# A graph kernel on one core: gathering each chunk of edges once, into a ring of 16 slots

## The chip, the cores and the metric

The kernel runs on one core of a Trainium2 chip. The metric is device time in microseconds, from start to end of one execution. The engines are PE (matmul), DVE (vector), ACT (scalar), POOL (GpSimd, which issues the gathers here) and SP (which issues plain DMAs).

## What is computed

A graph network over 12,500 nodes of 128 values and 200,000 edges. `dst` is sorted; `src` is random. Cut to what matters:

```python
dst = minimum((12500 * uniform(200000) ** 2.0).astype(int32), 99999)   # then sorted, src alike
h = relu(layernorm(x))
for l in (1, 2):                                   # two attention layers, 4 heads of 32
    q, k, v = h @ Wq + bq, h @ Wk + bk, h @ Wv + bv
    e = edge_weight @ We
    alpha = (q[dst] * (k[src] + e)).sum(per head) / sqrt(32)
    w = softmax of alpha over the edges of each dst
    h = segment_sum((v[src] + e) * w, dst) + h @ Ws + bs
x1 = x + h
h = relu(layernorm(x1))
m = tensor_product(h[src], edge_attr_9, w0..w4)    # messages
out = x1 + segment_sum(m, dst) / sqrt(10)
```

## The kernel before, in words

**Chunks, steps, groups.** Edges are cut into NT = 521 chunks of 384 (C = 3 tiles of P = 128). Nodes are cut into 98 blocks of 128. Since `dst` is sorted, a chunk belongs to one block or to a few neighbours, and a *step* is one pair of chunk and block: 521 + 97 = 618 steps. In a step, edges of other blocks get a one-hot row of zeros. Steps are run in groups of NCH = 8; there are G = 78 groups, so 624 steps in an attention pass and 618 in the message pass, which stops early. All loops run over pairs of groups (16 steps), with the first two and last groups written out.

**Preparation** (`step_tables`, lines 155 to 362) finds each step's chunk and block, gathers the rows of src, dst, weight and attributes by step, transposes them and stores them to DRAM by step (`slot_src`, `slot_dloc`, `slot_ew`, `slot_coef`), with the block's column for three widths in `chunk_block`.

**Node phases** (`node_phase`) make q in SBUF and the k,v table in DRAM; they are not touched.

**Attention pass** (`attention_pass`, line 728, run twice). SP loads each group's src indices, local dst, weights and block columns (line 854) once buffers come free (waits at lines 875 to 887). POOL gathers k and v rows of each step, three indirect DMAs of 128 rows (line 905), into two buffers of 8 steps; it waits at line 899 until the step two groups earlier has been weighted. On DVE a step is: the product of k and q (line 1081, which waits for the gather, for PE's q rows and for the previous reduce, line 1077), one register load for the block's column (line 1104), three one-hots for the step after next (line 1071), the weighted values of the step 13 earlier (line 1099), the reduce of the product (line 1087) and the add of PE's sums to the table (line 1114). Between these stand the pieces of the softmax maximum, one chain per group (lines 1127 to 1215). LAG = 5 sets the 13 steps: 8 of a group and 5 more. PE loads a register for the q rows (line 930).

**Message pass** (`message_pass`, line 1278). POOL gathers h rows (line 1370), again into two buffers of 8 steps. Per step ACT makes three `apart` tiles (line 1396), scales the gathered rows (lines 1401 and 1404) and finishes the one-hots (line 1407); DVE makes three products (line 1459), one more (line 1464), two sums (lines 1474 and 1478) and the add to the table (line 1442), with one register load (line 1434); PE sums over edges (line 1422). SP loads indices, local dst, coefficients and columns (lines 1344 to 1354).

POOL's gather of a step, before:

```python
for r in range(C):
    s = q * T + ch * C + r
    pool.indirect_dma_start(
        out=kv[:, s, :], out_offset=None, in_=kv_d,
        in_offset=bass.IndirectOffsetOnAxis(ap=idx[:, s:s + 1], axis=0)).then_inc(S["kv"][q][ch], 16)
```

Of the kernel before, what the change touches and what calls it, by code (L numbers as in the profile page):

```python
# [21 lines left out]
ALU = mybir.AluOpType  # L22
# [8 lines left out]
H = 4  # L31
# [5 lines left out]
QW = 136  # L37
OW = 136
MW = 352
NCOEF = 13  # L40
BIG = 1e38
# [5 lines left out]
CLAMPED = "the block numbers are clamped to 0 .. blocks - 1 where they are made"  # L47


def ceil_div(a, b):  # L50
    return (a + b - 1) // b


def sizes(n_nodes, n_edges):

    nb = ceil_div(n_nodes, P)
    nt = ceil_div(n_edges, C * P)
    groups = ceil_div(nt + nb - 1, NCH)
    groups += groups % 2
    return nb + nb % 2, nt, groups, ceil_div(groups * NCH, P)  # L60

# [43 lines left out]
def build(nc, x_p, src_t, dst_t, dlast, ew_t, attr_t, weights, out):  # L105
# [5 lines left out]
    assert n_rows == NBE * P and src_t.shape[0] == NT + 1 and G >= 6 and NBE >= 4  # L111
# [4 lines left out]
    idx_d = scratch("slot_src", (P, SP), I32)  # L116
    dl_d = scratch("slot_dloc", (P, SP), F32)
    ew_d = scratch("slot_ew", (P, SP), F32)
    coef_d = scratch("slot_coef", (P, SP, NCOEF), F32)
    brow_d = scratch("chunk_block", (3, NBLK * P), I32)  # L120
# [5 lines left out]
    with ExitStack() as top:  # L126
# [6 lines left out]
        iota_i = top.enter_context(nc.sbuf_tensor("iota_i", [P, P], I32))  # L133
# [21 lines left out]
def step_tables(nc, sem, env):  # L155
# [4 lines left out]
    ident, ident_b, iota_b, iota_i = env["ident"], env["ident_b"], env["iota_b"], env["iota_i"]  # L160
# [5 lines left out]
    with ExitStack() as c:  # L166
        def sb(name, shape, dt=F32):
            return c.enter_context(nc.sbuf_tensor(name, shape, dt))

        last_i = sb("last_i", [P, NT], I32)  # L170
# [13 lines left out]
        b_s = sb("b_s", [P, 3, NBLK])  # L184
        b_rows = sb("b_rows", [NBLK, 3, P], I32)
        rows_s = sb("rows_s", [P, 2, R], I32)
# [3 lines left out]
        rows_sf = sb("rows_sf", [P, R])  # L190
        rows_df = sb("rows_df", [P, R])
        rows_dl = sb("rows_dl", [P, R])
        o_src = sb("o_src", [P, 2, P, C], I32)
        o_dl = sb("o_dl", [P, 2, P, C])
        o_w = sb("o_w", [P, 2, P, C])
# [7 lines left out]
        bt = sem("pre_bt"); br = sem("pre_br"); bout = sem("pre_bout")  # L203
# [5 lines left out]
        T_READY = 10 + NBLK  # L209
        B_READY = 14 + NBLK  # L210
# [9 lines left out]
        def _(pool):  # L220
# [8 lines left out]
            for k in range(NBLK):  # L229
# [3 lines left out]
                for buf, tab in ((rows_s, "src_t"), (rows_d, "dst_t"), (rows_w, "ew_t"), (rows_a, "attr_t")):  # L233
# [5 lines left out]
        def _(sp):  # L239
            sp.dma_start(last_i[:, :], env["dlast"].partition_broadcast(P)).then_inc(dl_in, 16)  # L240
            sp.wait_ge(br, 3)
            sp.dma_start(env["brow_d"].rearrange("w (k p) -> k w p", p=P), b_rows[:, :, :]).then_inc(bout, 16)
            for k in range(NBLK):
                q = k % 2
                sp.wait_ge(ev, 3 * C * (k + 1))
                cols = slice(k * R, (k + 1) * R)
                for ap, buf in ((env["idx_d"], o_src), (env["dl_d"], o_dl), (env["ew_d"], o_w)):
                    sp.dma_start(ap[:, cols], buf[:, q, :, :].rearrange("p n r -> p (n r)")).then_inc(st[q], 16)
                sp.wait_ge(coz, NCOEF * (k + 1))
                sp.dma_start(env["coef_d"][:, cols, :], o_co[:, q, :, :]).then_inc(st[q], 16)  # L250
            sp.wait_ge(bout, 16)
            for q in range(2):
                sp.wait_ge(st[q], 64 * ((NBLK + 1 - q) // 2))

        @block.tensor
        def _(pe):
            pe.wait_ge(consts, 4)
            pe.wait_ge(cd, B_READY)
            for w in range(3):
                pe.transpose(ps[0][0:NBLK, w, :], b_s[:, w, :], ident[:, :]).then_inc(bt, 1)  # L260
            pe.wait_ge(br, 3)
            for k in range(NBLK):
                q = k % 2
                pe.wait_ge(rf, 3 * (k + 1))
                for r in range(C):
                    n = k * C + r
                    if n >= C:
                        pe.wait_ge(ev, 3 * (n - C + 1))
# [3 lines left out]
                    pe.transpose(ps[r][:, 0, :], rows_sf[:, e], ident[:, :])  # L272
# [8 lines left out]
        def _(act):  # L281
            for n in range(NBLK * C):
# [6 lines left out]
                act.wait_ge(ev, 3 * (n + 1))  # L289
                act.activation(o_at[:, 8, :, r], ps[r][:, 3, :], ACT.Copy).then_inc(atc, 1)  # L290
                if r == C - 1:
                    act.wait_ge(atc, 3 * (n + 1))
                    if k >= 2:
                        act.wait_ge(st[k % 2], 64 * (k // 2))
# [4 lines left out]
        def _(dve):  # L299
# [24 lines left out]
            link(dve.tensor_tensor(b_f[:, :], step_f[:, :], t_f[:, :], ALU.subtract))  # L324
            assert n[0] == T_READY
            link(dve.tensor_scalar(b_n[:, :], b_f[:, :], float(nb - 1), None, ALU.min))
            for w, width in enumerate((QW, OW, MW)):
                link(dve.tensor_scalar(b_s[:, w, :], b_n[:, :], float(width), None, ALU.mult))
            assert n[0] == B_READY
            dve.wait_ge(bt, 3)  # L330
            for w in range(3):
# [1353 lines left out]
```

## Time and profile before

| what | value |
|---|---|
| median of 3 runs | 7799.4 us (7798.56 to 7802.42) |
| the profiled execution, span | 7801.3 us |
| POOL busy | 5436.3 us (70%) |
| DVE busy | 5965.4 us (76%) |
| PE busy | 4723.8 us (61%) |
| ACT busy | 3892.6 us (50%) |
| gathers in attention / message pass | 3744 / 1854 |

The profiled execution's own time is its span, within 2 us of the median. Busy is time in which an engine executes; instructions of its sequencer (register loads and sums, waits, jumps, DMA issues) are not counted as busy. A row of the profile names the line of the kernel, the engine, the operation and, as out<-in, the tiles. "Idle before" is the time the engine sat idle ahead of an instruction, and behind the arrow stands what ended it; "issue" means that nothing which the profile shows was waited for.

### The profile page before, as it was taken

What the parts mean: (1) busy time and instruction counts of PE and PEld (TensorE: products, weight loads), DVE (VectorE), ACT (ScalarE), POOL (GpSimd) and SP (SyncE); (2) the same over time, 40 slices, a digit from 0 to 9 for tenths busy, and PEclk for the clock granted to TensorE, in tenths of its full rate; (3) what the DMA queues carried; (4) which work ended last, traced back from release to release, by engine and by line L of the source; (5) the groups of instructions that cost most, each with busy time, mean ns of one, the idle gap of its engine ahead of it and who ended that gap; (6) DMA issues with size and microseconds to landing.
All of it is one profiled execution on the core that took longest, in us unless ns stands there. A gap on an engine that the chain in (4) does not pass through costs nothing. (4 is left out here: it accounts for less than half of the span.)

```text
span 7801.3 us, 130653 instructions
## 1 busy us (share of the span) xinstructions
PE 4723.8 (61%) x26501; PEld 3535.2 (45%) x26501; DVE 5965.4 (76%) x19291; ACT 3892.6 (50%) x13005; POOL 5436.3 (70%) x5728
## 2 busy tenths in 40 slices
PE   5666666666666666666666666642555555555557
PEld 3555555555555445555555555531222222222226
DVE  5677777777777777777777777778888888888886
ACT  5333333333333223333333333337888888888885
POOL 2577777777777357777777777734777777777773
PEclk8798888898888889899889999977999999999999
DMA  6433333333333443333333333343222222222222
GB/s 223 129 107 106 106 107 106 106 106 107 106 107 106 104 130 106 107 106 106 106 107 106 107 107 107 106 105 107 59 58 59 58 59 59 59 59 58 59 58 87
DMA packets 428991, 755.60 MB, mean 97 GB/s; under 512 B 185650, under 2 KB 262849, under 8 KB 427281
## 3 DMA queue, kind: packets, MB, share of 16 engines
q0 software_dynamic: 256400, 682.20, 30.8%
q1 hardware_dynamic: 172160, 69.67, 3.5%
q14 instruction: 406, 3.32, 0.1%
q8 instruction: 25, 0.41, 0.0%
HBM read 677.91 MB, written 73.54 MB: 96 GB/s over the span
## 5 line engine op out<-in xcount | busy, mean ns | idle before, releaser
L905 POOL DMA_INDIRECT e_kv<-kv,e_idx x3744 | 3553.9, 949 | 1156.7 <-issue 1051.2
L1370 POOL DMA_INDIRECT m_hv<-h_planar,m_idx x1854 | 1749.5, 944 | 572.3 <-issue 442.8
L1422 PE MATMUL m_agg<-m_vals,m_oh 128*128 128x352 f32 x3708 | 1273.1, 481 | 1213.6 <-DVE m_vals L1478 1213.6
L1023 ACT ACTIVATE e_qw<-e_q_ps 128x12 f32<-128x12 f32 x1248 | 239.2, 192 | 2553.4 <-DVE e_prod L1081 2553.3
L945 PE MATMUL e_agg<-e_vals,e_ohf 128*128 128x136 f32 x7488 | 1337.7, 322 | 260.4 <-DVE e_vals L1099 224.6
L1422 PEld LDWEIGHTS m_agg<-m_vals,m_oh 128*128 128x128 f32 x3708 | 666.2, 193 | 1820.1 <-issue 1351.4
L1081 DVE TENSOR_TENSOR e_prod<-e_kv,e_q_ps 128x384 f32<-128x384 f32 x1248 | 684.9, 549 | 1043.2 <-DMA e_kv<-kv,e_idx 656.5
L922 PE MATMUL e_ohT_ps<-ident_b,e_oh 128*128 128x128 bf16 x3744 | 469.4, 241 | 1393.1 <-DVE e_oh L1071 1388.9
L945 PEld LDWEIGHTS e_agg<-e_vals,e_ohf 128*128 128x128 f32 x7488 | 1102.3, 216 | 445.0 <-issue 268.6
L935 PE MATMUL e_q_ps<-qtab,e_ohT 128*128 x7488 | 1243.3, 310 | 44.9 <-ACT e_ohT L998 38.2
L1459 DVE TENSOR_TENSOR m_prod<-m_hv,m_co_ps 128x384 f32<-128x384 f32 x1854 | 921.5, 555 | 387.2 <-DMA m_hv<-h_planar,m_idx 384.1
L935 PEld LDWEIGHTS e_q_ps<-qtab,e_ohT 128*128 128x128 f32 x7488 | 1108.9, 219 | 77.6 <-issue 75.7
L922 PEld LDWEIGHTS e_ohT_ps<-ident_b,e_oh 128*128 128x128 bf16 x3744 | 240.9, 104 | 1609.3 <-DVE e_oh L1071 1601.7
L1401 ACT ACTIVATE m_vals<-m_hv,m_co 128x128 f32<-128x128 f32 x1854 | 608.9, 391 | 402.3 <-DMA m_hv<-h_planar,m_idx 401.9
L998 ACT ACTIVATE e_ohT<-e_ohT_ps 128x384 f32<-128x384 bf16 x1248 | 607.7, 487 | 356.8 <-PE e_ohT_ps L922 354.5
L1071 DVE TENSOR_SCALAR e_oh<-iota_b,e_dl 128x128 bf16<-128x128 bf16 x3744 | 742.1, 255 | 42.9 <-issue 27.7
L1099 DVE TENSOR_TENSOR e_vals<-e_kv,e_p_ps 128x384 f32<-128x384 f32 x1248 | 677.4, 543 | 2.5 <-issue 1.2
L1087 DVE TENSOR_REDUCE e_alpha<-e_prod 128x12 f32<-128x384 f32 x1248 | 675.5, 541 | 0.0
L1006 ACT ACTIVATE e_ohf<-e_oh 128x384 f32<-128x384 bf16 x1248 | 641.7, 514 | 14.2 <-PE e_agg L945 13.6
L1396 ACT ACTIVATE m_apart<-iota_b,m_dl 128x128 f32<-128x128 bf16 x1854 | 599.6, 386 | 18.7 <-PE m_agg L1422 18.6
L1404 ACT ACTIVATE m_vals<-m_hv,m_co 128x32 f32<-128x32 f32 x1854 | 450.9, 306 | 0.0
L1407 ACT ACTIVATE m_oh<-m_apart,m_one 128x384 f32<-128x384 f32 x618 | 370.4, 599 | 0.0
(174 smaller groups left out, 5798.1 us busy)
## 6 DMA issues: line engine op xcount, KB each, us to landing
e_kv<-kv,e_idx POOLq DMA_INDIRECT x3744
m_hv<-h_planar,m_idx POOLq DMA_INDIRECT x1854
kv<-n_kvs POOLq DMA_DIRECT2D x28, 896.0 KB, 4.9
n_xin<-x_p SPq DMA_DIRECT2D x28, 448.0 KB, 4.0
skip<-n_kvs POOLq DMA_DIRECT2D x28, 448.0 KB, 5.5
n_sin<-skip SPq DMA_DIRECT2D x28, 448.0 KB, 4.7
slot_coef<-o_co SPq DMA_DIRECT2D x5, 2496.0 KB, 9.6
m_co<-slot_coef SPq DMA_DIRECT2D x78, 156.0 KB
```

What stands on the lines that cost most here:

```text
L905: pool.indirect_dma_start(out=kv[:, s, :], out_offset=None, in_=kv_d, in_offset=bass.IndirectOffsetOnAxis(ap=idx[:, s:s + 1], axis=0)).the ...
L922: last = pe.transpose(ohT_ps[:, r * P:(r + 1) * P], oh[:, q * T + ch * C + r, :], ident_b[:, :])
L935: last = pe.matmul(q_ps[:, ch % 2, r * QW:r * QW + D + H], ohT[:, ch % 2, r, :], qtab[:, bass.ds(col, D + H)], start=True, stop=True)
L945: last = pe.matmul(agg[:, ch % 2, 0:OW], ohf[:, ch % 2, r, :], vals[:, ch % 2, r, :], start=(r == 0), stop=(r == C - 1))
L1006: act.activation(ohf[:, u % 2, :, :], oh[:, q * T + u * C:q * T + (u + 1) * C, :], ACT.Copy).then_inc(S["ohf"], 1)
L1071: last = dve.tensor_scalar(oh[:, q * T + s, :], iota_b[:, :], dl[:, q, s:s + 1], None, ALU.is_equal)
L1081: dve.tensor_tensor(prod[:, :, :], kv[:, s:s + C, 0:D], q_ps[:, ch % 2, 0:C * QW].rearrange("p (r w) -> p r w", w=QW)[:, :, 0:D], ALU.mult ...
L1087: dve.tensor_reduce(alpha[:, q, :, ch * C:(ch + 1) * C].rearrange("p h r -> p r h"), prod[:, :, :].rearrange("p r (h c) -> p r h c", h=H), ...
L1099: dve.tensor_tensor(vals[:, ch % 2, :, 0:D].rearrange("p r (h c) -> p r h c", h=H), kv[:, s:s + C, D:2 * D].rearrange("p r (h c) -> p r h ...
L1370: pool.indirect_dma_start(out=hv[:, s, :], out_offset=None, in_=env["h_d"], in_offset=bass.IndirectOffsetOnAxis(ap=idx[:, s:s + 1], axis=0 ...
L1422: last = pe.matmul(agg[:, ch % 2, 0:MW], oh[:, ch % 2, r, :], vals[:, ch % 2, r, :], start=(r == 0), stop=(r == C - 1))
L1459: dve.tensor_tensor(p, hv[:, here, MUL + i * MUL:MUL + (i + 1) * MUL].unsqueeze(2) .to_broadcast((P, C, 4, MUL)), cp[:, q, s0:s0 + C, i:12 ...
```

## The change

Each chunk is gathered once per pass, in the order of chunks, into a ring of RING = 16 slots. A table of records, one per step, of chunk + 1, slot and block, is made in preparation and stays in SBUF (`rec`), as do local dst (`dlr`, bf16), weights (`wr`) and the last step of each chunk (`lastr`). Each engine loads a step's record into registers and addresses ring, tables and weights through them. SP relays: it counts landed slots into one semaphore, and behind each landed chunk waits until the last step of the chunk 13 earlier is done and counts a free slot for POOL. The three one-hot instructions of a step become one. In the message pass ACT issues the coefficient DMAs. Preparation no longer gathers or stores src, and stores neither local dst nor weights. The core of the diff:

```diff
-QW = 136
+QW = 132
+RING = 16
+AHEAD = 3
+REC = 3
+MASK = 1023
...
+def count(value):
+    return value & MASK
...
+def over_chunks(eng, nt, group):
+    full, rest = nt // RING, nt % RING
+    pairs = full // 2
+    group(0, 0, RING)
+    group(0, 1, RING)
+    with eng.Fori(1, pairs - 1) as m:
+        group(m, 0, RING)
+        group(m, 1, RING)
...
-                for buf, tab in ((rows_s, "src_t"), (rows_d, "dst_t"), (rows_w, "ew_t"), (rows_a, "attr_t")):
+                for buf, tab in ((rows_d, "dst_t"), (rows_w, "ew_t"), (rows_a, "attr_t")):
...
+def relay(nc, sp, S, L, NT, idx, src_p, lastr, freed):
...
+        for j in range(n):
+            sp.wait_ge(S["slot"][j], (2 * m + q) * (16 * C) + (16 * C * (L * slot_uses(NT, j) + 1)))
+            sp.nop(nofuse=True)
+            sp.sem_inc(S["landed"], 1)
+            t = (2 * m + q) * RING + j + AHEAD
+            if static and not RING <= t < NT:
+                continue
+            end = nc.values_load(lastr[0:1, bass.ds(t - RING, 1)], engines=(mybir.EngineType.SP,), min_val=0,
+                                 max_val=lastr.shape[1] + P, skip_runtime_bounds_check_because=CLAMPED)
+            freed(sp, end)
+            sp.nop(nofuse=True)
+            sp.sem_inc(S["free"], 1)
...
+def gather_chunks(pool, S, L, NT, ring, idx, table):
+    def group(m, q, n):
+        pool.wait_ge(S["idx"][q], m * 16 + (16 * (L * ((NI + 1 - q) // 2) + 1)))
+        for j in range(n):
+            if not (isinstance(m, int) and m == 0 and q == 0):
+                pool.wait_ge(S["free"], (2 * m + q) * RING + (j - RING + 1 + L * (NT - RING)))
+            pool.nop(nofuse=True)
+            for r in range(C):
+                s = j * C + r
+                pool.indirect_dma_start(
+                    out=ring[:, s, :], out_offset=None, in_=table,
+                    in_offset=bass.IndirectOffsetOnAxis(ap=idx[:, q * RING * C + s:q * RING * C + s + 1], axis=0))\
+                    .then_inc(S["slot"][j], 16)
+    over_chunks(pool, NT, group)
...
+            def freed(sp, end):
+                sp.wait_ge(S["vals"], count(end) + (L * G * NCH + 1))
...
-                for r in range(C):
-                    s = ch * C + r
-                    last = dve.tensor_scalar(oh[:, q * T + s, :], iota_b[:, :], dl[:, q, s:s + 1], None, ALU.is_equal)
-                last.then_inc(S["oh"], 1)
+                s = q * T + ch * C
+                dve.tensor_tensor(oh[:, s:s + C, :], iota_b[:, :].unsqueeze(1).to_broadcast((P, C, P)),
+                                  dlr[:, tiles(m, q, ch, C)].unsqueeze(2).to_broadcast((P, C, P)),
+                                  ALU.is_equal).then_inc(S["oh"], 1)
...
+            def record(at, n):
+                return nc.values_load_multi_w_load_instructions(
+                    rec[0:1, bass.ds(at, n)], engines=(mybir.EngineType.DVE,), min_val=0, max_val=NT,
+                    skip_runtime_bounds_check_because=CLAMPED)[1]
             def products(m, q, ch):
...
                     dve.wait_ge(S["red"], done(cm, cq, NCH, (ch - 1) % NCH + 1))
-                dve.wait_ge(S["kv"][q][ch], nth(m, 16 * C))
+                chunk, slot = record(place(m, q, ch), 2)
                 dve.wait_ge(S["qmm"], done(m, q, NCH, ch + 1))
-                s = q * T + ch * C
-                dve.tensor_tensor(prod[:, :, :], kv[:, s:s + C, 0:D],
+                dve.wait_ge(S["landed"], count(chunk) + L * NT)
+                dve.tensor_tensor(prod[:, :, :], kv[:, bass.ds(slot.with_bounds(max_val=RING - 1) * C, C), 0:D],
...
                     if was:
-                        col = block_column(*was)
-                    if now and now[2] == 0:
-                        col0 = block_column(*now)
+                        b_was, _, slot_now, b_now = record(place(*was) + 2, 4)
+                    elif now:
+                        _, slot_now, b_now = record(place(*now), 3)
...
 def message_pass(nc, sem, env):
+            def freed(sp, end):
+                sp.wait_ge(rd, count(end) + 1)
+                sp.nop(nofuse=True)
+                sp.wait_ge(a0, count(end) + 1)
...
+                    if ch == 2 and n and not (isinstance(m, int) and m == G // 2 - 1 and q == 1):
+                        om, oq = prev(m, q)
+                        act.wait_ge(a0, done(om, oq, NCH, NCH))
+                        act.nop(nofuse=True)
+                        coefficients(act, om + 1, oq)
...
-                    dve.wait_ge(hs[q][ch], m * (16 * C) + (16 * C + earlier))
+                    chunk, slot = record(mybir.EngineType.DVE, place(m, q, ch), 2)
+                    landed(dve, chunk)
```

## Rows read from the trace of the kernel before

**Rows 1.** The page's head and busy line.
```profile
span 7801.3 us, 130653 instructions
PE 4723.8 (61%) x26501; PEld 3535.2 (45%) x26501; DVE 5965.4 (76%) x19291; ACT 3892.6 (50%) x13005; POOL 5436.3 (70%) x5728
```

**Rows 2.** Busy time by stage: length, PE, PEld, DVE, ACT, POOL; clock, DMA share, GB/s.
```profile
250.00:2630.00 2380.00, 1543.95 (x10337) 1294.65 (x10338) 1782.08 (x6781) 850.06 (x2955) 1777.84 (x1872) 0.88 0.38 105
2815.00:5195.00 2380.00, 1537.98 (x10364) 1286.00 (x10363) 1793.43 (x6781) 848.97 (x2962) 1773.43 (x1870) 0.89 0.38 105
5358.00:7695.00 2337.00, 1276.71 (x3724) 669.39 (x3725) 1936.00 (x4344) 1899.06 (x6263) 1749.51 (x1854) 0.98 0.23 59
```

**Rows 3.** Costliest groups of the page: busy us, mean ns, idle before, what ended it.
```profile
L905 POOL DMA_INDIRECT e_kv<-kv,e_idx x3744 | 3553.9, 949 | 1156.7 <-issue 1051.2
L1370 POOL DMA_INDIRECT m_hv<-h_planar,m_idx x1854 | 1749.5, 944 | 572.3 <-issue 442.8
```

**Rows 4.** Timeline of POOL in attention pass 1: start, us, [idle before].
```profile
1516.36 0.94 POOL L905 DMA_INDIRECT e_kv<-kv,e_idx  x1 [0.30 <-issue]
1517.61 0.95 POOL L905 DMA_INDIRECT e_kv<-kv,e_idx  x1 [0.31 <-issue]
```

**Rows 5.** DVE's waits, attention pass 1, then the message pass: us, times, longest.
```profile
DVE e_prod L1081 <- DMA e_kv<-kv,e_idx: 317.5, 328, 4.3
...
DVE e_fx L1150 <- ACT e_rw L1031: 27.4, 34, 1.0
...
DVE m_prod L1459 <- DMA m_hv<-h_planar,m_idx: 384.1, 601, 1.4
```

**Rows 6.** Timeline of DVE in attention pass 1, over two steps and a loop's end.
```profile
1516.51 0.54 DVE L1099 TENSOR_TENSOR e_vals<-e_kv,e_p_ps 128x384 f32<-128x384 f32 x1
1516.97 0.54 DVE L1087 TENSOR_REDUCE e_alpha<-e_prod 128x12 f32<-128x384 f32 x1
1517.44 0.28 DVE L1114 TENSOR_TENSOR otab<-e_agg,otab 128x136 f32 x1
1519.24 0.55 DVE L1081 TENSOR_TENSOR e_prod<-e_kv,e_q_ps 128x384 f32<-128x384 f32 x1 [1.52 <-DMA e_kv<-kv,e_idx]
1519.71 0.57 DVE L1071 TENSOR_SCALAR e_oh<-iota_b,e_dl 128x128 bf16<-128x128 bf16 x3
1520.20 0.55 DVE L1099 TENSOR_TENSOR e_vals<-e_kv,e_p_ps 128x384 f32<-128x384 f32 x1
...
1521.79 0.20 DVE L1124 COPY e_d<-e_dl 128x96 f32<-128x96 f32 x1
1525.86 0.56 DVE L1081 TENSOR_TENSOR e_prod<-e_kv,e_q_ps 128x384 f32<-128x384 f32 x1 [3.87 <-issue]
```

**Rows 7.** Timeline of DVE in the message pass: a loop's end, then one step.
```profile
5482.53 0.55 DVE L1478 TENSOR_TENSOR m_vals<-m_vals,m_prod 128x384 f32<-128x384 f32 x1
5483.53 1.49 DVE L1459 TENSOR_TENSOR m_prod<-m_hv,m_co_ps 128x384 f32<-128x384 f32 x3 [0.45 <-DMA m_hv<-h_planar,m_idx]
...
6502.17 1.49 DVE L1459 TENSOR_TENSOR m_prod<-m_hv,m_co_ps 128x384 f32<-128x384 f32 x3 [0.47 <-DMA m_hv<-h_planar,m_idx]
...
6504.73 0.55 DVE L1478 TENSOR_TENSOR m_vals<-m_vals,m_prod 128x384 f32<-128x384 f32 x1
```

**Rows 8.** DVE's sequencer (DVEq), single lines: ns least/median/most.
```profile
L1104 DVEq TENSOR_LOAD <-e_bB x1404: 298/307/556, 307.6 to 5192.1; - x176
...
L1079 DVEq ALU_OP  x1036: 40/40/40, 322.6 to 5099.8; - x173
```

**Rows 9.** SP's sequencer (SPq), single lines: a wait and a DMA issue.
```profile
L876 SPq EVENT_SEMAPHORE  x152: 17/17/17, 285.6 to 5100.5; - x152
...
L1353 SPq DMA_DIRECT2D m_co<-slot_coef x78: 332/333/432, 5357.0 to 7647.7; - x78
```

**Rows 10.** Groups of the preparation, 0 to 110 us: busy us, mean ns, idle before.
```profile
L234 POOL DMA_INDIRECT rows_s<-src_t,t_i x5 | 4.9, 986 | 35.1 <-PE pt L277 25.9 <-DVE b_n L326 9.0 <-issue 0.3
```

More of the change, by code:

```diff
@@ L44 @@
 SCALE = float(1.0 / np.sqrt(np.float32(CH)))
-CLAMPED = "the block numbers are clamped to 0 .. blocks - 1 where they are made"
+CLAMPED = "the records of the steps are clamped to the chunks and blocks that exist where they are made"
 def ceil_div(a, b):
     return (a + b - 1) // b
+def count(value):
+    return value & MASK
 def sizes(n_nodes, n_edges):
@@ L60, in sizes, with ring_groups, slot_uses @@
     return nb + nb % 2, nt, groups, ceil_div(groups * NCH, P)
+def ring_groups(nt):
+    return ceil_div(nt, RING)
+def slot_uses(nt, j):
+    return (nt - j + RING - 1) // RING
+def over_chunks(eng, nt, group):
[6 more added lines that the diff above has]
+        group(m, 1, RING)
+    for i in range(2 * (pairs - 1), full):
+        group(i // 2, i % 2, RING)
+    if rest:
+        group(full // 2, full % 2, rest)
 def blocks_per_batch(nbe):
@@ L721, in attention_sems, with indices @@
     s = {k: sem("a_" + k) for k in names}
-    for k in ("idx", "dl", "bA", "w", "bB"):
-        s["ld_" + k] = [sem(f"a_ld_{k}{q}") for q in range(2)]
-    s["kv"] = [[sem(f"a_kv{q}_{c}") for c in range(NCH)] for q in range(2)]
-    return s
+    s["idx"] = [sem(f"a_idx{q}") for q in range(2)]
+    s["slot"] = [sem(f"a_slot{j}") for j in range(RING)]
+    s["landed"] = sem("a_landed")
+    s["free"] = sem("a_free")
+    return s
+def relay(nc, sp, S, L, NT, idx, src_p, lastr, freed):
+    NI = ring_groups(NT)
+    def indices(i_m, q, n):
+        sp.dma_start(idx[:, q * RING * C:q * RING * C + n * C], src_p[:, bass.ds((2 * i_m + q) * (RING * C), n * C)])\
+            .then_inc(S["idx"][q], 16)
+    def group(m, q, n):
+        static = isinstance(m, int)
+        if not (static and m == 0 and q == 0):
+            nm, nq = (m, 1) if q == 0 else (m + 1, 0)
+            left = NT - (2 * nm + nq) * RING if static else RING
+            if left > 0:
+                indices(nm, nq, min(left, RING))
+        for j in range(n):
[10 more added lines that the diff above has]
+            sp.sem_inc(S["free"], 1)
+    indices(0, 0, RING)
+    indices(0, 1, RING)
+    over_chunks(sp, NT, group)
@@ L1271, in _ @@
             turns(dve, turn)
-            col = block_column(G // 2 - 1, 1, NCH - 1)
-            add_sums(G // 2 - 1, 1, NCH - 1, col)
+            b_was, = record(place(G // 2 - 1, 1, NCH - 1) + 2, 1)
+            add_sums(G // 2 - 1, 1, NCH - 1, column(b_was))
 def message_pass(nc, sem, env):
-    G, NBE = env["G"], env["NBE"]
-    iota_b = env["iota_b"]
+    G, NBE, NT = env["G"], env["NBE"], env["NT"]
+    iota_b, dlr, rec, lastr = env["iota_b"], env["dlr"], env["rec"], env["lastr"]
     mtab = env["mtab"]
+    S = env["att"]
+    L = 2
     with ExitStack() as c:
@@ L1334, in back, with place, record, slot_tiles @@
             return (m, q, ch - 1) if ch >= 2 else (*prev(m, q), NCH + ch - 1)
+        def place(m, q, ch):
+            return (2 * m + q) * (NCH * REC) + ch * REC
+        def record(eng, at, n):
+            return nc.values_load_multi_w_load_instructions(
+                rec[0:1, bass.ds(at, n)], engines=(eng,), min_val=0, max_val=NT, skip_runtime_bounds_check_because=CLAMPED)[1]
+        def slot_tiles(slot):
+            return bass.ds(slot.with_bounds(max_val=RING - 1) * C, C)
+        def landed(eng, chunk):
+            eng.wait_ge(S["landed"], count(chunk) + L * NT)
+            eng.nop(nofuse=True)
@@ L1373, in _ @@
-            whole(pool, group)
+            gather_chunks(pool, S, L, NT, hv, idx, env["h_d"])
         @block.scalar
```

274 lines of the change are left out of this document (100 added, 174 removed).

## The prediction

> **What bounds the kernel now.** I began with the page's span and busy line [rows 1]: DVE has the largest busy share, 76%, POOL 70%. Averages like these mix stages, so next came the busy times by stage [rows 2]. Two attention passes of 2380 us each and the message pass of 2337 us hold 7097 of 7801 us. Then I asked who waits for whom inside them.
>
> POOL issues one gather after another. The two gather groups [rows 3] have 3744 and 1854 of them, 0.949 and 0.944 us each, and 1051 of the 1157 us, 443 of the 572 us of idle time before them are "issue", not a wait for another engine. The timeline [rows 4] shows the beat: starts at 1516.36 and 1517.61, 1.25 us apart. With idle time, the groups come to (3553.9 + 1156.7) / 3744 = 1.258 us a gather and to 1.252 in the message pass, the waits at each pass's start included; between that and the beat I take 1.255 and 1.249. Three gathers make a step: **3.765 us in attention, 3.746 in the message pass**; a pass is 624 x 3.765 = 2350 us, the message pass 618 x 3.746 = 2315. 5598 gathers cover about 7010 us, 90% of the span. DVE, in contrast, waits for gathered rows [rows 5]: 317 us in attention pass 1, 384 us in the message pass. So POOL's issue rate sets the pace, and DVE's 76% is what comes next.
>
> **What the next bound is.** DVE was busy 1782 us in attention pass 1 [rows 2] for 78 x 8 = 624 steps: 2.86 us a step. Two kinds of idle time are DVE's own, though the gathers hide them today. At the loop's end [rows 6] DVE's copy ends at 1522.0 and the next instruction starts at 1525.86, 3.87 us of "issue", once per 16 steps: 0.24 a step. And once per 8 steps it waits up to 1.0 us for ACT's e_rw [rows 5]: 0.12. Together **3.2 us a step**. In the message pass the timeline of one step [rows 7] runs from 6502.17 to the end at 6505.28; the next start would overlap that end by 0.09 us: 3.02 us.
>
> **Removed: 16.5% of the gathers.** 200,000 edges are 521 chunks of 384. Today each of 624 (message: 618) steps gathers its own chunk; a chunk that straddles a border between blocks of 128 nodes is gathered for each block. After, POOL issues 521 x 3 = 1563 per pass. 618 gathers fewer in attention x 1.255 = 776 us, 291 fewer in the message pass x 1.249 = 363 us: 1139 us if POOL stays the bound everywhere.
>
> It can't. dst is 12500 u^2, sorted: at fraction s of the chunks the block number is 98 s^2, so a chunk takes 1 + 0.376 s steps. Early, a step still costs nearly a full gather time; at the end it costs 3.765 / 1.376 = 2.74 us, less than DVE needs. With DVE's step c, a pass takes 521 times the integral over s of the larger of 3.765 and c (1 + 0.376 s): 2113 us for c = 3.35, 2233 for 3.6, 2352 for 3.8.
>
> **Added: register loads on DVE.** A load into a register holds the engine's sequencer for 307 ns, and a register sum 40 ns [rows 8]; each row is for one register. Today's load sits behind the product: 1519.24 to the next start at 1519.71 is 0.47 us [rows 6], and 0.31 fits in it, for nothing. After, a step has two:
> - A load of chunk and slot behind the wait for the previous reduce and ahead of the product. Queued behind it on DVE is everything of the step. The reduce that starts at 1516.97 ends at 1517.51; load plus four register operations and the wait on the landed count (0.31 + 4 x 0.06 with gaps) gives 1518.1, where today the product could start near 1517.65, behind the add. Exposed 0.45 in such a plain step, near nothing where scans run behind the reduce. Taken: 0.3.
> - A load of four registers behind the product. At 0.31 it stays hidden; cover gone, each further ns is paid.
>
> What several registers in one load cost, no row shows. Bounds: 0.31 in all, or 0.31 for each, 0.61 and 1.23. It is one instruction, nearest to the row of one load; I take 0.31 and keep the other end for the range. Address arithmetic (record place, dlr column, times 132, 136 or 352) adds some 40 ns operations, 0.1 a step. So **c = 3.2 + 0.3 + 0.1 = 3.6** in attention: 2233 against 2350, **-117 a pass, -234**.
>
> **Message pass.** DVE's load stands behind the last add, 0.55 us long, and is covered. ACT's own work is 1899 / 618 = 3.07 us a step [rows 2], and DVE's pace covers it; its load is covered by activations queued ahead, its coefficient DMA (0.33 us on SP now [rows 9]) and one copy per 8 steps add under 0.1. Both loop bodies grow: at the message loop's end DVE goes from line 1478 at 5482.53 to the next product at 5483.53, 0.45 us of idle ended by a gather [rows 7], so without the stall of the attention loop. If it gains one, of up to 3.9 us [rows 6], it costs 0.19 to 0.24 a step. I take 3.02 + 0.05 + 0.2 = 3.3: 2084 against 2315, **-230**. Bounds: 3.1 and 3.6. The Trainium skill ("Runtime: NRT & Kernel Launch", Instruction fetch mechanics) has instructions refilled in blocks of 256, with a stall where a taken branch leaves the window; by it the longer loops would stall, and without it the message pass would be some 80 us better.
>
> **The rest.** The three one-hot instructions (start to start 0.49 us, 1519.71 to 1520.20 [rows 6]) become one of 384 elements; such ones start 0.46 apart (1516.51, 1516.97): nothing. Preparation loses 5 gathers of source rows at 0.99 us [rows 10] and the casts behind them, of which ACT's coefficient work hides a part: 0 to 10 us, taken 5. SP gives up five small DMAs a group and takes the relay: per chunk a wait (17 ns [rows 9]), a count, a load of 0.31, waits, a count, under 1 us against 2.7 or more per chunk. PE keeps one load a step. The ring frees a chunk 13 steps after its product, as the two buffers of 8 steps do now; POOL keeps about three chunks of lead early, so the loop stall of 3.9 us may now and then reach POOL: up to 20 us, inside the range.
>
> **Sum.** 7801.3 - 234 - 230 - 5 = 7332. The profiled span is 1.9 us from the median of 7799.4, 0.03%, so I say **7330**. Its own range, with c from 3.35 to 3.8 and the message bounds, is 7050 to 7650.
>
> **Rivals.**
> - **Register loads priced by register** (slower). Place: DVE in attention, at both loads. Halfway between the bounds, 0.46 and 0.77: the first adds 0.15, the second outlasts its cover by 0.33, c = 4.1, above POOL's 3.765. Then 624 x 4.1 = 2558, +208 a pass; message at 3.4, -185. 7801 + 416 - 190 = about 8030. At the far end c = 4.65: 8760. It decides from c = 3.92, about 0.1 us per further register. For it: the 307 ns of one register may be mostly the reading of its word. Against: one instruction, and no row shows more than one register. The Trainium skill (same page and section) puts a register load at about 200 ns per register even in bulk, measured on loads from HBM. By that the loads are 0.51 and 0.91, c about 4.25, the whole about 8200; one register from SBUF takes 307 here, so the figure isn't far off.
> - **POOL stays the bound**: the waits that I add to DVE overlap. 7801 - 1139 - 5 = 6657. Against: DVE's 2.86 us of work exceeds 2.74.
> - **The relay is the new wait.** SP counts chunk i+1 as landed only behind the freeing of chunk i-13, which with one step per chunk is the step just before. If SP's part, some six instructions at 0.06 with gaps, 0.4 us, falls between every two DVE steps, c = 4.0 in attention's first half: about 7600. Against: the reduce and the load run meanwhile.
> - **It doesn't do what it says**: gather count unchanged. Only if groups ran by steps; the loop runs over chunks. 7800 to 7900.
>
> **How the numbers follow.** Forecast 0.50, by-register loads 0.30, POOL-bound 0.07, relay 0.08, no effect 0.05. Faster: 0.50 + 0.07 + 0.05 of the relay = 0.62. Same (within 0.2%, what a measurement here can tell from no change): 0.03. Slower: 0.30 and the rest, 0.35. Range 7050 to 8050: it leaves out the POOL-bound case and the by-register case's upper half. Both signs hold weight, hence the own range above.
>
> **What would show it.** After: 3126 + 1563 gathers still about 0.95 us each, back to back early in each pass, with waits on the freed count late. The register load of four beside today's 307 ns decides between forecast and main rival: under 0.4 us for me, over 0.6 against. In the timeline the product should start about 0.5 us behind the reduce's end; DVE's steps 3.5 to 3.7 us in attention throughout the second half, about 3.3 in the message pass; the message loops with a stall at the jump. I am wrong if DVE steps exceed 3.9 from the first chunk on, or if the idle time on DVE is ended by SP.

## The result, and the profile after

The changed kernel takes **8418.2 us** (median of 4 runs, 8417.6 to 8425.4) against 7800.9 us of the kernel before on the same chip: ratio 1.079, 95% interval 1.078 to 1.081. It is slower; I had forecast 7330 us.

The page's head and busy line of the changed kernel; the span is 2 us below the median:

```profile
span 8416.4 us, 150709 instructions
PE 5203.5 (62%) x26486; PEld 3911.8 (46%) x26487; DVE 6028.3 (72%) x16780; ACT 3902.3 (46%) x13084; POOL 4629.3 (55%) x4814
```

Its busy times by stage, columns as in [rows 2]:

```profile
250.00:2965.00 2715.00, 1734.11 (x10301) 1447.31 (x10301) 1808.90 (x5505) 854.36 (x2943) 1507.05 (x1563) 0.79 0.27 76
3160.00:5915.00 2755.00, 1758.27 (x10298) 1466.51 (x10298) 1809.70 (x5494) 853.55 (x2941) 1518.96 (x1563) 0.78 0.26 75
6115.00:8300.00 2185.00, 1320.99 (x3708) 692.00 (x3708) 1922.83 (x4328) 1876.61 (x6337) 1465.59 (x1554) 0.96 0.21 53
```

POOL did give up its gathers, 3126 and 1563 left of 3744 and 1854, at 968 and 944 ns (the page's groups, as [rows 3]), and it now waits for freed slots:

```profile
L812 POOL DMA_INDIRECT e_kv<-kv,e_idx x3126 | 3026.0, 968 | 2339.4 <-SPq L792 1465.5
...
L812 POOL DMA_INDIRECT m_hv<-h_planar,m_idx x1563 | 1474.8, 944 | 655.8 <-issue 439.0
```

So POOL is the bound no more. The attention passes are longer all the same, 2715 and 2755 us for 2380, the message pass shorter, 2185 for 2337. DVE has the same work in attention, 1809 us for 1782 [rows 2], but in more time: it stands still. Where, the groups of DVE in pass 1 tell (busy us, mean ns, idle just before, and what ended it):

```profile
L1105 DVE TENSOR_TENSOR e_oh<-iota_b,dlr 128x384 bf16<-128x384 bf16 x624 | 348.2, 558 | 356.2 <-ACT e_ohf L1043 230.4 <-issue 111.7
L1121 DVE TENSOR_TENSOR e_prod<-e_kv,e_q_ps 128x384 f32<-128x384 f32 x624 | 345.9, 554 | 524.5 <-issue 394.2 <-PE e_q_ps L972 92.8 <-SPq L783 37.4
```

The 524.5 us before the product stood there before the change too (526.5), mostly as waits for gathered rows [rows 5]. The 356.2 us before the one-hot, 0.57 a step, are new; before it was 18. The name "ACT e_ohf" must not be believed: the one-hot waits for the e_ohf of the step whose buffer it takes, 16 before its own, which is long done. The timeline of one step shows what lies there:

```profile
1498.59 0.55 DVE L1127 TENSOR_REDUCE e_alpha<-e_prod 128x12 f32<-128x384 f32 x1
1499.05 0.29 DVE L1153 TENSOR_TENSOR otab<-e_agg,otab 128x136 f32 x1
1500.13 0.56 DVE L1121 TENSOR_TENSOR e_prod<-e_kv,e_q_ps 128x384 f32<-128x384 f32 x1 [0.79 <-issue]
1501.38 0.56 DVE L1105 TENSOR_TENSOR e_oh<-iota_b,dlr 128x384 bf16<-128x384 bf16 x1 [0.69 <-ACT e_ohf L1043]
```

Product to one-hot takes 1.25 us, 0.47 before [rows 6]. Single lines of DVE's sequencer (ns least/median/most), each row that of one short stretch, give the loads in it: a load of two words ahead of the product, one of four behind it, and for contrast one of four at 1524.9:

```profile
L1110 DVEq TENSOR_LOAD <-rec x1: 524/524/524, 1499.3 to 1499.3; - x1
...
L1110 DVEq TENSOR_LOAD <-rec x1: 962/962/962, 1500.3 to 1500.3; - x1
...
L1110 DVEq TENSOR_LOAD <-rec x1: 349/349/349, 1524.9 to 1524.9; - x1
```

One word takes 307 ns, two about 525, four 962, so 218 ns for each further word, except in 2 steps of 8, where four take about 350. The records are three words apart and this load starts at word 2 of one: in just these 2 steps its start is a multiple of four words, 16 bytes. Loads of two words take 525 at each of their starts.

### The profile page after: what moved, and what is told of

Same layout as the page of the kernel before. It is cut to its first block and busy times, and to the rows that moved or that the text cites. A ratio compares the mean times of both kernels' runs of the same rounds, so it can differ in the third digit from the quotient of the medians.

```text
span 8416.4 us, 150709 instructions
## 1 busy us (share of the span) xinstructions
PE 5203.5 (62%) x26486; PEld 3911.8 (46%) x26487; DVE 6028.3 (72%) x16780; ACT 3902.3 (46%) x13084; POOL 4629.3 (55%) x4814
## 5 line engine op out<-in xcount | busy, mean ns | idle before, releaser
L812 POOL DMA_INDIRECT e_kv<-kv,e_idx x3126 | 3026.0, 968 | 2339.4 <-SPq L792 1465.5
L1460 PE MATMUL m_agg<-m_vals,m_oh 128*128 128x352 f32 x3708 | 1321.0, 496 | 1038.0 <-DVE m_vals L1517 1037.9
L812 POOL DMA_INDIRECT m_hv<-h_planar,m_idx x1563 | 1474.8, 944 | 655.8 <-issue 439.0
L982 PE MATMUL e_agg<-e_vals,e_ohf 128*128 128x136 f32 x7488 | 1500.7, 349 | 259.8 <-DVE e_vals L1138 234.2
L972 PE MATMUL e_q_ps<-qtab,e_ohT 128*128 x7488 | 1449.2, 346 | 30.5 <-ACT e_ohT L1035 20.3
L982 PEld LDWEIGHTS e_agg<-e_vals,e_ohf 128*128 128x128 f32 x7488 | 1230.5, 237 | 475.0 <-issue 423.2
L972 PEld LDWEIGHTS e_q_ps<-qtab,e_ohT 128*128 128x128 f32 x7488 | 1312.8, 253 | 59.9 <-issue 57.7
L1105 DVE TENSOR_TENSOR e_oh<-iota_b,dlr 128x384 bf16<-128x384 bf16 x1248 | 696.6, 558 | 724.4 <-ACT e_ohf L1043 492.8
L1439 ACT ACTIVATE m_vals<-m_hv,m_co 128x128 f32 x1854 | 600.0, 386 | 8.2 <-SPq L783 7.9
L1442 ACT ACTIVATE m_vals<-m_hv,m_co 128x32 f32 x1854 | 451.1, 306 | 0.0
```

The costliest lines, as they stand in the source:

```text
L812: pool.indirect_dma_start(out=ring[:, s, :], out_offset=None, in_=table, in_offset=bass.IndirectOffsetOnAxis(ap=idx[:, q * RING * C + s:q ...
L972: last = pe.matmul(q_ps[:, ch % 2, r * QW:r * QW + D + H], ohT[:, ch % 2, r, :], qtab[:, bass.ds(col, D + H)], start=True, stop=True)
L982: last = pe.matmul(agg[:, ch % 2, 0:OW], ohf[:, ch % 2, r, :], vals[:, ch % 2, r, :], start=(r == 0), stop=(r == C - 1))
L1105: dve.tensor_tensor(oh[:, s:s + C, :], iota_b[:, :].unsqueeze(1).to_broadcast((P, C, P)), dlr[:, tiles(m, q, ch, C)].unsqueeze(2).to_broad ...
L1460: last = pe.matmul(agg[:, ch % 2, 0:MW], oh[:, ch % 2, r, :], vals[:, ch % 2, r, :], start=(r == 0), stop=(r == C - 1))
```

## The experiments

**Theory A**: the price of several words in one load, by where they start, made the attention step longer. **R** (B in the first four runs): the relay, the ring or POOL sets the pace. **P**: price by number of words alone. Each ratio is against runs of the kernel before on the same chip.

### Loads added to the kernel before, and to the relay: nothing was added

```diff
+ words(2)                # before_plus_loads: ahead of the product
+ words(3)                # both kernels: ahead of the one-hots
# relay_slower, on the changed kernel, once per chunk:
+ for _ in range(2):
+     nc.values_load(lastr[0:1, bass.ds(t - RING, 1)], engines=(SP,), ...)
```

> The kernel before, with two register loads added per attention step on DVE and nothing else: two words ahead of the product, behind the wait for the reduce, and three words behind the product (the values go unused). Gathers, buffers and POOL's waits are as before; no relay. Theory A (the loads on DVE, about 0.3 us for the first word and 0.2 for each further one, set the new pace): attention steps of 4.1 to 4.4 us, total 8200 to 8500 us. Theory B (SP's relay or the ring makes the change slow): loads hide behind the gathers, 7800 to 7880 us.

> The kernel before with only the three-word load behind the product. Theory A: it outlasts the product by about 0.6 us, DVE's own step goes from 3.2 to 3.8 us, at the edge of the gathers' 3.77: 7820 to 8000 us. Theory B: 7800 to 7830.

> The kernel after, with two more register loads on SP per chunk between landed and freed (0.27 us each, 0.54 us per chunk). Theory A: the relay isn't on the path in attention, total within 0.5% of the kernel after (8418 us). Theory B (relay is the bound): each chunk costs 0.54 us more, 1563 x 0.54 = +840 us, up to 9260 us.

Measured: 7799.1 us (ratio 1.000, 0.999 to 1.001), 7799.8 (1.000, 0.999 to 1.001), 8402.9 (1.078, 1.075 to 1.081). All three show only what a run without any addition gives. The single lines of before_plus_loads have 1404 loads of DVE, as before [rows 8], and not one more:

```profile
L1110 DVEq TENSOR_LOAD <-e_bB x1404: 298/307/558, 305.1 to 5187.5; - x176
```

The values weren't used, and the loads never came to the program; relay_slower has as many loads on SP, 1515, as the changed kernel. The next doses add theirs into an address.

### The first load moved ahead of its wait

```diff
+ chunk, slot = record(place(m, q, ch), 2)
  dve.wait_ge(S["red"], ...)
- chunk, slot = record(place(m, q, ch), 2)
```

> The kernel after, with DVE's load of chunk and slot put ahead of the wait for the previous reduce instead of behind it: same instructions, other order. Theory A: 0.3 to 0.45 us of each of 1248 attention steps come back, total 7860 to 8050 us. Theory B: no change, 8418 us.

8401.1 us, ratio 1.077 (1.074 to 1.081), where A gave hundreds of us: for the first load its number falls. The 17 us below 8418 are no gain either, since relay_slower, to which nothing was added, came to 8403. The groups of pass 1 show the idle time before the product fallen from 524.5 to 442.6 us, and that before the one-hot risen from 356.2 to 396.1:

```profile
L1105 DVE TENSOR_TENSOR e_oh<-iota_b,dlr 128x384 bf16<-128x384 bf16 x624 | 349.2, 560 | 396.1 <-ACT e_ohf L1043 280.2 <-issue 100.2
L1121 DVE TENSOR_TENSOR e_prod<-e_kv,e_q_ps 128x384 f32<-128x384 f32 x624 | 345.9, 554 | 442.6 <-issue 296.6 <-PE e_q_ps L972 99.8 <-SPq L783 36.0
```

The sequencer isn't far enough ahead to make use of the place: the moved loads began at 1524.5 and 1528.5, both when the addition into otab (1524.29, 1528.31) had begun. The two attention passes together got 72 us shorter, and the message pass, whose source is untouched, 55 us longer, which comes back below.

### The same words, aligned

Records of four words, the fourth the block of the step before, so that one aligned record holds what the second load needs. (The last steps of the chunks, which SP loads, move into the same tile.)

```diff
- REC = 3
+ REC = 4
- b_was, _, slot_now, b_now = record(place(*was) + 2, 4)
+ _, slot_now, b_now, b_was = record(place(*now), 4)       # aligned_second
- chunk, slot = record(place(m, q, ch), 2)
+ chunk, slot, _, _ = record(place(m, q, ch), 4)           # aligned_all, messages too
```

> The changed kernel, with records of four words (chunk, slot, block, block of the step before) in place of three, so that the attention steps' second register load takes four words that start at a multiple of four; the first loads still take two words. Theory A (the price of the multi-word load, by where its words start, is what made the change slower): in the changed kernel the second load took 962 ns in 6 steps of 8 and 352 ns in the 2 whose words start at a multiple of four; here all take about 352 ns, the attention step goes from 4.35 to about 3.9 us, and the total from 8418 to about 7850 us (7750 to 7950). Rival R (SyncE's relay gives chunks late or GpSimd's gathers set the pace): the loads get shorter but the total stays above 8300, with VectorE's products waiting for landed chunks. Rival P (price is by the number of registers, the 352 ns have another cause): loads stay at 960 ns, total 8400.

> The same, and every first load (attention on VectorE, messages on ScalarE and VectorE) also takes the whole four-word record. Theory A: the first load goes from 525 to about 352 ns, although it now reads twice the words; attention step by 0.17 us less (about 3.7), message step from 3.5 to 3.3 to 3.45, total about 7550 us (7400 to 7700). Rival P: four words cost 962 ns in each first load, total above 8900. Rival R: total unchanged from the kernel with the aligned second load.

**7863.6 us** (1.007, 1.005 to 1.009) and **7604.8 us** (0.974, 0.972 to 0.975), as A had it: 555 us from where one load's words start, and 259 more by reading four words in place of two, on ACT too, where such a load goes from 491 to 309 ns. The single lines of aligned_all, then its groups in pass 1:

```profile
L1113 DVEq TENSOR_LOAD <-rec x2498: 316/342/596, 252.7 to 5205.6; - x193
```

```profile
L1108 DVE TENSOR_TENSOR e_oh<-iota_b,dlr 128x384 bf16<-128x384 bf16 x624 | 348.3, 558 | 63.5 <-issue 11.3
L1124 DVE TENSOR_TENSOR e_prod<-e_kv,e_q_ps 128x384 f32<-128x384 f32 x624 | 345.8, 554 | 412.4 <-issue 290.3 <-PE e_q_ps L975 70.4 <-SPq L786 51.7
```

The idle time before the one-hot is gone, 63.5 for 356.2, that before the product down to 412.4. R and P fall as causes of the changed kernel's loss. The mean granted clock of TensorE in pass 1 (a share of 2.4 GHz), 0.88 before and 0.79 in the changed kernel, is 0.89 here, with the same work on PE, so it followed the longer step; DVE's wait for PE's q rows differs by 22 us (92.8 and 70.4) of the 365 that the pass got shorter.

### The dose, with nothing else changed

The kernel before with one more load of four words of a tile of zeros per step (in 15 steps of 16, by the 1170 lines below), the sum added into an address:

```diff
+ off = zeros(1, 4)       # dose_unaligned; dose_aligned: zeros(0, 4)
- kv[:, s:s + C, D:2 * D]
+ kv[:, bass.ds(off + s, C), D:2 * D]
```

> The kernel before, with one more register load ahead of each step's one-hots: four words of a small tile of zeros, starting at word 1, added to the address of the weighted values, so that nothing can drop it; three register additions come with it. Theory A: the load takes about 960 ns; VectorE's step of about 3.2 us of work gets 1.1 us longer, 4.3 us, and takes the bound from GpSimd: total 7800 + 2 x 624 x 0.55 = about 8490 us (8250 to 8650). Rival R (the load lies beside other work and the slowdown came from relay, ring or gathers): within 1% of 7800.

> The same with the four words starting at word 0: the instructions are the same, the start alone differs. Theory A: the load takes about 352 ns; VectorE's step comes to 3.2 + 0.5 = 3.7 us, about what GpSimd sets anyway: total 7800 to 7950. Rival P (price by register count): as the unaligned dose, about 8490. Rival R: within 1% of 7800, and so does the other.

8092.8 us (1.036, 1.034 to 1.038) and 7819.8 (1.001, 1.000 to 1.002). The single lines of the two:

```profile
L1076 DVEq TENSOR_LOAD <-e_zero x1170: 965/969/1204, 306.4 to 5478.7; - x195
```

```profile
L1076 DVEq TENSOR_LOAD <-e_zero x1170: 338/343/601, 305.6 to 5201.7; - x195
```

The instructions are the same, the first word alone differs: 969 ns against 343. That 343 costs nothing here shows GpSimd's pace still over it. The first came out below its range: a step was 4.0 us (2491 us over 623 steps), not 4.3. The group of the one-hots in its pass 1 shows why:

```profile
L1072 DVE TENSOR_SCALAR e_oh<-iota_b,e_dl 128x128 bf16<-128x128 bf16 x1872 | 369.8, 267 | 520.4 <-ACT e_ohf L1007 360.1 <-issue 158.9 <-DMA e_dl<-slot_dloc 1.4
```

The load held the one-hots up for 0.83 us a step (520.4 us over 624 steps, 18.0 before), where I had expected 1.1; the rest of it lies beside other work. 4.0 less 0.83 leaves 3.2 us for DVE's own step, what I had put.

### The relay slowed for good

aligned_all with the two extra loads per chunk added into the awaited value: `end = end + nc.values_load(lastr[0:1, 1:2], ...)`, twice.

> The kernel with aligned four-word records (7605 us), with SyncE's relay made slower: two more register loads of 268 ns for each chunk, of a word that holds zero, added to the value that it waits for, so that they can't be dropped; the notices that a chunk has landed or its slot is free come up to 0.6 us later. Theory A (the relay has slack): within 0.5% of 7605. Rival R (its notices lie on the path): up to 1042 x 0.6 = 625 us more in the two attention passes alone, at least 100 us.

7615.2 us (0.975, 0.973 to 0.976), 10 us above aligned_all; this time SP's sequencer has the 3030 extra loads, 268 ns each. Against 100 to 625 us if they lay on the path: the relay has slack in aligned_all. In the changed kernel itself, whose steps are longer, it wasn't tried.

### Fewer loads, and earlier ones

aligned_hoisted moves the first load of aligned_all as above. one_load packs slot and block of the step 13 back and the block of the one 14 back into word 3 of the step's own record, and one_load_hoisted moves that one load ahead of the wait.

```diff
- _, slot_now, b_now, b_was = record(place(*now), 4)
+ chunk, slot, _, x = record(place(m, q, ch), 4)   # the step's only load
+ weighted(*now, x & 15); add_sums(*was, column(x >> 11)); rescale(hm, hq, column((x >> 4) & 127))
```

> The kernel with aligned four-word records in every load (7605 us), with the attention step's first load moved ahead of its wait for the reduction before it. Theory A (the loads stand in VectorE's own stream, each operation of it queued behind them) allows at most the 0.34 us of that load per step, 1248 x 0.34 = 424 us: 7180 us at best. Theory Q (VectorE's sequencer gets only few instructions ahead of its datapath, as load_hoisted showed, where the load still began no earlier than the sum's addition) expects much less: 7500 to 7600 us. Rival R (relay or gathers set the pace at this point): no change at all, 7605.

> The kernel with aligned four-word records, with the fourth word of a step's record made to hold slot and block of the step that is 13 steps back and the block of the one 14 back, packed, so that an attention step takes one register load in place of two; three or four register operations of 45 ns unpack it. Theory A: the step loses the second load of 342 ns and its address operation of 57 ns and gets 0.1 to 0.2 us of register operations, most of them beside VectorE's work: 3.79 us becomes about 3.45, the total about 7180 us (7080 to 7350). Rival R (relay, gathers or TensorE's chain set the pace by now): above 7500.

> The kernel one_load with that one load moved ahead of the wait for the reduction before. Theory A at its best hides the 0.34 us: 6800 us. Theory Q: within 1.5% of one_load, somewhat below it. If it is slower, the load now delays an operation that the wait did not.

7606.5 us (0.974, 0.972 to 0.975), 7528.2 (0.964, 0.962 to 0.965), 7425.0 (0.951, 0.949 to 0.952). one_load misses its range: I had counted the second load at its full 0.4 us, but an aligned one lies beside the product, 0.55 us long. What it really held up is the one-hot: from product to one-hot a step of one_load takes 0.48 us (1505.19 to 1505.67) where one of aligned_all takes 0.69 (1512.37 to 1513.06), and the 63.5 us of idle time before it in pass 1 are now 0.0:

```profile
L1132 DVE TENSOR_TENSOR e_prod<-e_kv,e_q_ps 128x384 f32<-128x384 f32 x624 | 346.0, 554 | 434.1 <-issue 279.2 <-SPq L794 77.4 <-PE e_q_ps L983 77.4
L1116 DVE TENSOR_TENSOR e_oh<-iota_b,dlr 128x384 bf16<-128x384 bf16 x624 | 342.5, 549 | 0.0
```

Before the product stand 434.1 us, 22 more than in aligned_all. 77.4 of them end with SP's notice and 77.4 with PE's q rows, so R, whose range this kernel's 7528 us lies in, isn't excluded here as it is for the changed kernel.

Something is lost in the message pass again. From the start of a stage's first product to that of its last, in us:

```
                    attention 1   attention 2   messages   median
before                  2353          2350        2301      7801
changed                 2698          2741        2169      8418
load_hoisted            2659          2708        2224      8401
aligned_second          2439          2475        2148      7864
aligned_all             2333          2384        2090      7605
aligned_hoisted         2303          2377        2123      7606
one_load                2262          2305        2153      7528
one_load_hoisted        2227          2262        2128      7425
placed_loops            2215          2134        2004      7178
```

one_load won 150 us in attention and lost 63 in a pass that it doesn't touch. aligned_hoisted, whose total is R's "no change at all", won 37 in attention and lost 33 there. DVE's jump in the message loop takes 2.8 to 3.5 us in these and 0.23 in aligned_all. one_load_hoisted came within 1.4% of one_load, as Theory Q had it.

### Where the loops lie

The timeline of DVE in the message pass, at a loop's end, in the changed kernel and then in load_hoisted (both loops have 359 instructions of DVE per round, the same ones):

```profile
6514.99 0.55 DVE L1517 TENSOR_TENSOR m_vals<-m_vals,m_prod 128x384 f32<-128x384 f32 x1
6517.95 1.49 DVE L1497 TENSOR_TENSOR m_prod<-m_hv,m_co_ps 128x384 f32<-128x384 f32 x3 [2.42 <-PE m_agg L1460]
```

```profile
7315.88 0.54 DVE L1517 TENSOR_TENSOR m_vals<-m_vals,m_prod 128x384 f32<-128x384 f32 x1
7319.72 1.49 DVE L1497 TENSOR_TENSOR m_prod<-m_hv,m_co_ps 128x384 f32<-128x384 f32 x3 [3.30 <-issue]
```

In the first, by the sequencer's lines, DVE takes 0.23 us from the jump to its next instruction and DVE waits for others: ScalarE, whose loop the change made longer (186 to 327 instructions per round), stands still 3.1 us at its own jump, where it took 0.2. In the second DVE stands still as well, 2.8 us. DVE's part of the message pass is the same in the source; what differs is the code ahead of it. Five kernels move the loops by semaphore increments that nobody waits for:

```diff
+ for _ in range((100, 65)[L]):                # placed_loops: ahead of each pass, on DVE
+     dve.sem_inc(S["pad"], 1)
+ for _ in range(200):                         # ahead of the message pass, on ScalarE (DVE: 3)
+     act.sem_inc(S["pad"], 1)
```

The expectations, in the order placed_loops, placed_pass2, changed_placed, before_placed, placed_all:

> The kernel one_load_hoisted (7425 us) with 100, 65 and 3 semaphore increments that nobody waits for put ahead of VectorE's part of attention pass 1, of pass 2 and of the message pass, and 200 ahead of ScalarE's part of the message pass: nothing changes but where the loops' instructions lie in the program. So far VectorE stood still for 2.7 to 3.4 us at the jump of every attention loop, and in the message loop of 359 instructions for 2.8 to 3.4 us in some kernels and 0.23 us in others, though its instructions are the same. Theory W (where a loop begins and ends against blocks of 256 instructions decides; fitted to 24 loops of these kernels: no stall if it ends in one block and begins at most some 150 instructions ahead of that block): all jumps take 0.2 to 0.3 us, 74 x 2.8 = 207 us less in attention and about 37 x 3.1 = 115 in the message pass: about 7100 us (7060 to 7200). Rival T (the length or what is queued behind the jump decides, not the place): the stalls stay, 7425 to 7440. The Trainium skill (Runtime: NRT & Kernel Launch, Instruction fetch mechanics) has a fetch in blocks of 256 and a stall at a taken branch whose target is out of the window.

> The same number of increments on VectorE, 168, but all ahead of attention pass 1 and none on ScalarE. Theory W: the loop of pass 1 stays stalled (it begins 57 instructions ahead of a block's end and spans three), those of pass 2 and of the message pass on VectorE lose the stall, ScalarE's in the message pass stays: 7425 - 104 - some 50 = about 7270 us (7220 to 7340), and step times differ between the passes. Rival T: 7425 to 7440.

> The changed kernel (8418 us), its loads as they are, with 110 and 122 increments ahead of VectorE's part of passes 1 and 2 and 200 ahead of ScalarE's of the message pass. Theory W: VectorE's jump in attention falls from 3.0 to 0.23 us, ScalarE's in the message pass from 3.1 to 0.2: 8418 - 207 - 90 = about 8120 us (8070 to 8200), still slower than before: the stalls are a part of what the loop costs, not what the change lost. Rival T: 8400 to 8430.

> The kernel before with 120 increments ahead of VectorE's part of attention pass 1. Theory W: the jump stalls of 2.8 to 3.4 us go in both passes. What bounds this kernel is GpSimd, 3.765 us a step, so by the reading of the bound the total stays within 0.5% of 7800 us although VectorE stands still for some 220 us less. If the total falls by more than 40 us, VectorE's stalls reached GpSimd, and the bound was read wrongly.

> placed_loops (7178 us) with 80 increments ahead of attention pass 1 and 85 ahead of pass 2 in place of 100 and 65: all but pass 1 lies as it did. In placed_loops pass 1 kept its stall of 3.1 us although my rule of blocks of 256 called it free, so that rule is wrong in its size; the place matters all the same (pass 2 and the message loop lost theirs). If pass 1's loop, 20 instructions earlier, loses the stall, it gets 37 x 2.8 = 104 us shorter: 7075 us (7050 to 7110), and a place 20 instructions off decides. If it stays, 7178, and where pass 1's loop could lie is open.

**placed_loops 7177.8 us (0.920, 0.918 to 0.921)**, the fastest of all; placed_pass2 7285.8 (0.933, 0.931 to 0.934); changed_placed 8475.7 (1.085, 1.084 to 1.087); before_placed 7813.7 (1.000, 0.999 to 1.001); placed_all 7226.5 (0.926, 0.925 to 0.928). The timeline of placed_loops at a jump of pass 1 and one of pass 2:

```profile
1013.49 0.20 DVE L1175 CAST e_d<-dlr 128x96 f32 x1
1017.55 0.55 DVE L1133 TENSOR_TENSOR e_prod<-e_kv,e_q_ps 128x384 f32<-128x384 f32 x1 [3.86 <-issue]
...
4020.88 0.20 DVE L1175 CAST e_d<-dlr 128x96 f32 x1
4022.11 0.55 DVE L1133 TENSOR_TENSOR e_prod<-e_kv,e_q_ps 128x384 f32<-128x384 f32 x1 [1.02 <-PE e_q_ps L984]
```

Pass 2 lost its stall (2262 to 2134 us), the message loop on both engines too (2128 to 2004), pass 1 kept it. That placed_loops fell into its range all the same is in part luck: these two gained 252 us, more than the 219 that I had counted for them. So the place decides, the same instructions stall or not; but the rule by which I chose the places is wrong. It called pass 1 free in placed_loops, both passes free in changed_placed, where all DVE stalls stayed and the message loop got one (hence 57 us slower, 52 of them in the message pass, though ScalarE lost its own), and pass 2 free in before_placed. placed_all moved pass 1's loop by 20 instructions, and its stall grew from 3.1 to 3.8 us at the median; the pass took 2260 us for 2215, more than 37 such jumps explain. The exact rule stays open, and so does the rest of placed_all's 49 us. The Trainium skill ("Runtime: NRT & Kernel Launch", Instruction fetch mechanics) has instructions fetched in blocks of 256, of which two are held, and a fetch where a taken branch leaves them; that a loop longer than one block stalls by its place fits it, that 359 instructions can jump in 0.23 us fits too, and no run here shows the blocks.

before_placed did what it was for. Its pass 1 lost the stall, and DVE's waits in pass 1 show where the time went, beside 317.5 and 180.0 of before:

```profile
DVE e_prod L1082 <- DMA e_kv<-kv,e_idx: 444.7, 450, 1.7
...
DVE e_prod L1082 <- issue: 30.0, 18, 3.2
```

150 us less of "issue", 127 more of waiting for gathers, the same total (7813.7 us against 7811.0 of the kernel before on that chip): the kernel before hid its stalls under POOL's pace.

## Why the prediction was wrong

- **The bound before: right.** before_placed, dose_aligned and [rows 5] agree that POOL set the pace and DVE had slack, and dose_unaligned gives DVE's own step of 3.2 us.
- **Gathers removed, POOL no more the bound: right**, 3126 and 1563 of them at nearly the old price.
- **The failed step: "What several registers in one load cost".** I took 0.31 us in all for four words, since it is one instruction. It is 0.31 plus 0.22 for each further word: 0.53 for the first load, 0.96 for the second, 0.35 only where four words start at a multiple of four. The second load was to stay hidden behind the product; it outlasts that cover, and the one-hot stood 0.57 us a step. The attention step came to 4.33 and 4.40 us (2698 and 2741 us over 623 steps) for 3.6. With all loads at 0.34 us the kernel takes 7605 us: 813 us of the miss of 1088 are this price, 722 of them in attention and 79 in the message pass.
- **Its rival had the mechanism, and 8418 lies between its two sizes.** "Priced by register" gave 8030 at half the price, 8760 at the full one. By number alone it was wrong too: four aligned words take 343 ns. The Trainium skill ("Runtime: NRT & Kernel Launch", Instruction fetch mechanics) puts a register load at about 200 ns per register. By that figure the prediction's estimate was 8200. The trace nearly agrees with it for words that aren't so aligned, 218 ns for each further one, and not for four that are. The nearest row was a row of one word, and no such row can tell a price per instruction from a price per word. The prediction says that no row shows it, and took the low end of its bounds all the same.
- **The step's other terms.** Even with cheap loads pass 1 took 2333 us for my 2233, 3.75 us a step for 3.6. The idle time before the product, 412 us or 0.66 a step, is more than my 0.3 for the load and 0.24 for the stall; 0.20 of it ends with PE's q rows (70.4 us) or SP's notice (51.7), which I had at nothing. Another 0.10 stands before the one-hot. The wait for e_rw (19.8 us) is 0.03 for my 0.12. Pass 2 took 2384, 0.08 us a step more; why it is longer wasn't tried.
- **Message pass: 132 us gained of 230.** I had the loads covered, and they were not: with aligned ones the pass takes 2090 us for 2169, a step 3.39 us for 3.52. That 2090 is near my 2084 is in part luck, since I had the stall at the loop's end on the wrong engine: DVE got none, ScalarE got 3.1 us. Without stalls the step is 3.25.
- **The relay: right that it has slack**, as far as tried (10 us for 0.5 us more per chunk in aligned_all).
- **Two slips in sums.** 16.5% of the gathers is attention's share; of all 5598 it is 16.2%. The bounds of c and of the message step, taken together, give about 7010 to 7720 us, not 7050 to 7650; 8418 lies outside both.

## What to carry to other kernels

Price a register load by its words, not as one instruction, and lay out what is read together as four words that start at a multiple of 16 bytes; then reading four costs little more than reading one (343 ns for 307), and this change turns from 7.9% slower to 2.6% faster. A load stalls everything behind it on its engine, and moving it up helps only as far as the sequencer runs ahead. Look at the jump of every long loop in the timeline, on each engine: 3 us may stand there or not for the same instructions, and code added far ahead of a loop can bring it, so compare stages, not totals.

## What the runs showed of the hardware that I had not expected

- A register load from SBUF on DVE: one word 307 ns, two 525, four 962 to 969, four from a multiple of four words 343 (dose_unaligned, dose_aligned: same instructions). Two words take 525 there too (aligned_second).
- A jump of a loop of 359 instructions took 0.23 us or 2.8 us on DVE by what code lay ahead of it; one of 374 took 0.23 (placed_loops, pass 2), one of 312 took 3.4 in the kernel before and 0.23 in before_placed (pass 1); ScalarE's of 327 took 3.1 and 0.2.
- A register load whose value nothing uses isn't in the program that runs.
